# Feed-forward stage of a decoder layer: second products begun ahead of the low-rank sum, its products added behind two batches in separate banks, VectorE's reading of the sum ahead of the next input's cast

### What is the reference?

```
lt = x[:, 1:17, :]; even = lt[:, ::2]; odd = lt[:, 1::2]        # 16 tokens of each batch
m1 = (even[:, :4, :, None] * odd[:, :4, None, :]).reshape(B, 1024, 256)
m2 = (even[:, 4:, :, None] * odd[:, 4:, None, :]).reshape(B, 256, 1024)
h = x @ W1.T + scale * einsum('bsd,bhd->bsh', x, m1) + b1
h = gelu(h)
out = h @ W2.T + scale * einsum('bsh,boh->bso', h, m2) + b2
x = layernorm(x + out)
```

### What was edited?

On TensorE, the first four tiles of the group's first batch are multiplied ahead of the low-rank sum; the low-rank products of two batches follow behind both batches' 24 matmuls each. Every batch of a pair has its own bank: the first pair banks 4 and 5, the second pair 6 and 7, which are also the banks of the hidden tiles 2, 3, 6 and 7, so that tiles 2 and 3 now wait for the previous group's r3. On VectorE, the scaling and splitting of the sum stands ahead of the cast of the next x.

```diff
-            def outputs(g, y):
-                for b in range(2):
-                    out = y_bank[y][0:S, b * E:(b + 1) * E]
-                    ...
-                    if y == 0 and b == 0:
-                        pe.wait_ge(s["tm_low"], g + 1)
-                        pe.wait_ge(s["spread_low"], g + 1)
-                    mm = product(pe, out, [a[:, tok] for a in tmp], ..., False, True)
+            def out(y, b):
+                return m.bank[4 + 2 * y + b][0:S, 0:E], slice((y * 2 + b) * S, (y * 2 + b + 1) * S)
+            def tiles(g, y, b, todo):
+                bank, tok = out(y, b)
+                for t in todo:
+                    if y == 0:
+                        pe.wait_ge(s["h_low"], g * TILES + t + 1)
+                    product(pe, bank, [a[:, t, tok] for a in hT], [a[:, t, :] for a in w2], t == 0, False)
+            def tokens(g, y):
+                if y == 0:
+                    pe.wait_ge(s["tm_low"], g + 1)
+                    pe.wait_ge(s["spread_low"], g + 1)
                 for b in range(2):
+                    bank, tok = out(y, b)
+                    mm = product(pe, bank, [a[:, tok] for a in tmp], ..., False, True)
                 mm.then_inc(s["y_ps"], 1)
 ...
                         after(pe, s["gelu_done"], g * TILES + t + 1 - len(h_bank))
+                        if t in (2, 3):
+                            after(pe, s["r3_done"], 2 * g)
 ...
+                    if isinstance(g, int) and g == 0:
+                        pe.wait_ge(s["w2_low"], 1)
+                    after(pe, s["r3_done"], 2 * g)
+                    tiles(g, 0, 0, range(0, 4))
                     pe.wait_ge(s["odd2_done"], g + 1)
                     ...
                     mm.then_inc(s["t_ps"], 1)
-                    if isinstance(g, int) and g == 0:
-                        pe.wait_ge(s["w2_low"], 1)
-                    after(pe, s["r3_done"], 2 * g)
-                    outputs(g, 0)
+                    tiles(g, 0, 0, range(4, TILES))
+                    tiles(g, 0, 1, range(TILES))
+                    tokens(g, 0)
                 if there(g + 1, N):
                     ...
                 if there(g, N):
-                    outputs(g, 1)
+                    for b in range(2):
+                        tiles(g, 1, b, range(TILES))
+                    tokens(g, 1)
 ...
-                        dve.tensor_tensor(r3[:, 2 * y:2 * y + 2, :], y_bank[y][0:S, :].rearrange("p (b e) -> p b e", b=2),
+                        dve.tensor_tensor(r3[:, 2 * y:2 * y + 2, :], m.psum[0:S, (4 + 2 * y) * 512:(6 + 2 * y) * 512].rearrange("p (b e) -> p b e", b=2)[:, :, 0:E],
 ...
-                if there(g + 1, N):
-                    after(dve, s["h_ps"], (g + 1) * TILES)
-                    after(dve, s["odd2_done"], g + 1)
-                    high(dve, x[0][:, :, :], m.x1T[:, :, bass.ds((g + 1) * FT, FT)]).then_inc(s["xh_done"], 1)
                 if there(g, N):
                     dve.wait_ge(s["t_ps"], g + 1)
                     dve.scalar_tensor_tensor(tm[:, :], t_bank[:, 0:FT], scale[:, 0:1], own_batch[:, :], ALU.mult, ALU.mult).then_inc(s["tm_done"], 1)
                     ...
                     dve.tensor_tensor(tmp[1][:, :], tm[:, :], tmp[0][:, :], ALU.subtract).then_inc(s["tm_low"], 1)
+                if there(g + 1, N):
+                    (the three lines of the next x, unchanged)
```

More of the change, by code:

```diff
@@ L1265, in ffn_phase @@
     h_bank = [m.bank[0], m.bank[1], m.bank[6], m.bank[7]]
-    c_bank, t_bank, y_bank = m.bank[2], m.bank[3], m.bank[4:6]
+    c_bank, t_bank = m.bank[2], m.bank[3]
     N = FGROUPS
@@ L1313, in _ @@
         def _(pe):
-            def outputs(g, y):
-                for b in range(2):
-                    out = y_bank[y][0:S, b * E:(b + 1) * E]
-                    tok = slice((y * 2 + b) * S, (y * 2 + b + 1) * S)
-                    for t in range(TILES):
-                        if y == 0 and b == 0:
-                            pe.wait_ge(s["h_low"], g * TILES + t + 1)
-                        product(pe, out, [a[:, t, tok] for a in hT], [a[:, t, :] for a in w2], t == 0, False)
-                    if y == 0 and b == 0:
-                        pe.wait_ge(s["tm_low"], g + 1)
-                        pe.wait_ge(s["spread_low"], g + 1)
-                    mm = product(pe, out, [a[:, tok] for a in tmp], [a[:, :, :].rearrange("p i n -> p (i n)") for a in spread2], False, True)
+            def out(y, b):
[10 more added lines that the diff above has]
+                    pe.wait_ge(s["spread_low"], g + 1)
+                for b in range(2):
+                    bank, tok = out(y, b)
+                    mm = product(pe, bank, [a[:, tok] for a in tmp], [a[:, :, :].rearrange("p i n -> p (i n)") for a in spread2], False, True)
                 mm.then_inc(s["y_ps"], 1)
@@ L1424, in step @@
                     dve.tensor_tensor(tmp[1][:, :], tm[:, :], tmp[0][:, :], ALU.subtract).then_inc(s["tm_low"], 1)
+                if there(g + 1, N):
+                    after(dve, s["h_ps"], (g + 1) * TILES)
+                    after(dve, s["odd2_done"], g + 1)
+                    high(dve, x[0][:, :, :], m.x1T[:, :, bass.ds((g + 1) * FT, FT)]).then_inc(s["xh_done"], 1)
                 if isinstance(g, int) and g == -1:
```

### What does the profiler show before the change?

One profiled execution on the slowest core, in us unless ns is written; L12 is line 12 of the kernel. 1 busy time (PEld: TensorE's weight loads), 2 busy tenths in 40 slices (PEclk: granted clock), 3 DMA queues, 4 the chain that ended last, 5 costly groups with the idle time before them and its releaser, 6 DMA issues. The chain is left out here.

```text
span 1118.2 us, 28106 instructions
## 1 busy us (share of the span) xinstructions
PE 941.0 (84%) x9336; PEld 775.7 (69%) x9336; DVE 803.9 (72%) x1526; ACT 577.5 (52%) x1188; POOL 604.9 (54%) x665
## 2 busy tenths in 40 slices
PE   3588788888674999999999999999874888998986
PEld 2577787777562677777777777777652777888875
DVE  3588888888647776667777777777744878777775
ACT  0565665655321576667676666776661232233222
POOL 4668867668558655555555555555201644433333
PEclk9699999999875999999999999999995899999999
DMA  4110110100134776666666766666503000000001
GB/s 128 33 26 18 33 33 16 33 16 16 45 87 112 183 180 163 154 159 169 175 166 162 168 166 164 157 164 171 131 3 94 5 4 22 21 21 21 21 16 34
DMA packets 84132, 97.54 MB, mean 87 GB/s; under 512 B 33074, under 2 KB 77172, under 8 KB 80884
## 3 DMA queue, kind: packets, MB, share of 16 engines
q1 hardware_dynamic: 84068, 96.73, 34.1%
HBM read 68.67 MB, written 27.87 MB: 86 GB/s over the span
## 5 line engine op out<-in xcount | busy, mean ns | idle before, releaser
L1122 ACT ACTIVATE PT<-bank 128x448 f32<-128x448 f32 x384 | 206.7, 550 | 141.0 <-PE bank L1006 137.8
L1088 DVE TENSOR_REDUCE nm<-bank 112x1 bf16<-112x375 f32 (+1 forms) x352 | 246.8, 722 | 32.3 <-PE bank L993 30.9
L993 PE MATMUL bank<-KS,QS 126*112 126x375 bf16 x512 | 148.2, 343 | 18.9 <-DVE nm L1088 11.0
L1504 POOL TENSOR_TENSOR hT<-h,hT 128x448 fp32r<-128x448 f32 x64 | 81.7, 1308 | 128.4 <-DVE hT L123 128.4
L1006 PE MATMUL bank<-QS,KS 127*128 127x112 bf16 x1536 | 139.1, 213 | 5.8 <-DMA QS<-mT 3.8
L123 POOL CAST kp<-kf 128x375 bf16<-128x375 f32 x64 | 47.3, 740 | 154.1 <-ACT kf L1157 138.9
L1006 PEld LDWEIGHTS bank<-QS,KS 127*128 127x128 bf16 x1536 | 98.1, 98 | 40.8 <-ACT PT L1122 8.8
L1469 ACT ACTIVATE h<-bank,b 128x448 f32<-128x448 f32 x64 | 40.7, 636 | 123.6 <-PE bank L1344 119.5
L130 PEld LDWEIGHTS bank<-w,hT 128*112 128x112 f32 x768 | 94.3, 177 | 8.5 <-issue 6.0
L130 PE MATMUL bank<-w,hT 128*112 128x256 f32 x768 | 98.8, 285 | 1.3 <-POOL hT L1504 1.3
L971 PE MATMUL bank<-PT,V 128*17 128x112 f32 x3072 | 98.7, 261 | 0.3 <-ACT aT L1127 0.2
(11 more groups left out here) (180 smaller groups left out, 2094.9 us busy)
## 6 DMA issues: line engine op xcount, KB each, us to landing
k_parts<-kp SPq DMA_DIRECT2D x32, 562.5 KB, 4.8
KS<-k_parts SPq DMA_DIRECT2D x32, 562.5 KB, 5.2
KS<-k_parts SPq DMA_DIRECT2D x32, 375.0 KB, 5.9
ctxr<-in_ctxT SPq DMA_DIRECT2D x32, 187.5 KB, 4.3
KS<-k_parts SPq DMA_DIRECT2D x32, 187.5 KB, 6.0
q_parts<-qp SPq DMA_DIRECT2D x16, 336.0 KB, 3.6
QS<-q_parts SPq DMA_DIRECT2D x32, 168.0 KB, 5.7
xT<-in_xT SPq DMA_DIRECT2D x16, 224.0 KB, 2.8
```

Of the source, the lines that this page charges most:

```text
L993: mm = pe.matmul(mx_bank[bank_of(g, h - first)][0:S, 0:SC], QS[kk][jj][0:SHIFT_ROW, h, :], KS[kk][jj][0:SHIFT_ROW, h, :], start=True, stop ...
L1088: dve.tensor_reduce(nm[:, first:first + n], src, AX.X, ALU.max, negate=True).then_inc(s["max_done"], 1)
L1122: act.activation(PT[(j * SLOTS + slot) % RING][:, :], st_bank[slot % 2][:, 0:W], ACT.Exp).then_inc(s["pt_done"], 1)
L1504: pool.tensor_tensor(hT[1][:, t, :], h[:, t, :], hT[0][:, t, :], ALU.subtract).then_inc(s["h_low"], 1)
```

### How fast was the old version?

| | us |
|---|---|
| median of 3 runs | 1119.67 (1118.08 to 1123.19) |
| the profiled execution's own time | 1119.99 |
| its span | 1118.2 |
| TensorE matmul busy | 941.0 (84%) |
| VectorE busy | 803.9 (72%) |
| ScalarE busy | 577.5 (52%) |
| GpSimd busy | 604.9 (54%) |

### Did it help?

Faster: a run takes 1.6% less time than it did.

The changed kernel takes 1101.01 us (median of 4 runs, 1099.58 to 1103.0), the kernel before 1118.88 us (median of 4). The ratio is 0.9841 (95% interval 0.9817 to 0.9865): 17.9 us less.

A forecast was written before the change was run, and what follows sets the result against it. GpSimd's low parts of hT were to bind each feed-forward group at 28.6 us instead of 30.64; 2.0 us in each of seven groups (14.3) and about 0.4 in the last led to 1105.5 us, range 1101.5 to 1112.5.

The forecast's parts named there:

- The wait for the scaled sum goes: Each feed-forward group: TensorE's 2.07 us wait for tmp's low part vanishes, its products starting about 1038.6, TensorE busy until 1042.3.
- The early tiles fill the 0.80 us wait for the last GELU: Ahead of each group's low-rank sum: 12 products needing only the first four tiles, 1.5 us, fill TensorE's 0.80 us wait.
- GpSimd's eight low parts of hT bind there: In each group GpSimd's low parts, ending 16.6 us behind the group's first product, set its length: 28.6 us.
- The odd tokens of the next input come just when TensorE arrives: End of the group's chain: cast near 0.7 us, then 2.23 and 0.73 us, bring them at about 1042.3, with TensorE.
- the sum of 28.6 us: Group length: 16.6 us to GpSimd's last low part, then 0.4, 3.0, 0.9 and 7.65 us.
- Seven groups at 2.0 us: Feed-forward stage: each of seven groups with a next input gets 2.0 us shorter, 14.3 us in all.
- 0.4 us in the last: Last feed-forward group, without a next input: gains about 0.4 us by the first wait, for the last GELU.
- The way to the other side: Next input: cast keeps 1.57 us, GpSimd's subtraction takes 4 to 5, TensorE waits 3 a group; about 1125 us, slower 0.03.

### Why the prediction missed its range, and what its steps came to

The main cause of the measured gain is that one wait left TensorE's path in every group of four batches: 2.07 us for the low part of the scaled low-rank sum, whose subtraction takes VectorE 2.39 us beside GpSimd. Either of two parts of the change takes it away by itself: with the low-rank products moved behind two batches alone a group fell from 30.62 to 28.19 us (the kernel took 1100.2 us), with VectorE's new order alone to 28.62 us (1103.5 us). The full change has 28.74 us a group and 1101.0 us, against 1118.9 before. A group is measured from one product for the next input to the same product a group later.

Point by point:

- **The wait for the scaled sum goes (forecast).** It did: the sum's products started 2.3 us after its low part was there, and the subtraction took 0.62 us instead of 2.39.
- **The early tiles fill the 0.80 us wait for the last GELU.** They did, and in the groups that have a next input they won nothing, which fits the forecast's reading that GpSimd's eight low parts of hT bind there. With the early tiles alone five of six groups stayed at 30.6 us: the 0.80 us came back as a 0.71 us wait for the eighth low part. Taking them out of the full change brought a group from 28.74 to 28.56 us, since they put the low-rank sum, and with it the next input, later: without them the wait for the odd tokens fell from 0.83 to 0.23 us. In the last group, which has no next input, they do save time: its stretch to the end of the span took 42.39 us with them and 42.98 without.
- **The odd tokens of the next input come just when TensorE arrives, at about 28.6 us a group.** This step failed: TensorE stood 0.72 to 0.83 us for them in six of seven groups, 0.23 in the first. By the forecast the sum's products start at 1034.5 (0.7 us later than before), and tokens and TensorE both come at 1042.3, which is 7.8 us behind. Measured in one group, the tokens' product could start at 8.06 us, as GpSimd's subtraction took 2.38 us instead of 2.23, while TensorE was through with both batches at 7.2 us. It was early because GpSimd's eight low parts of hT took 9.9 us where 10.25 had been read, and because 4.10 us of products lay behind them where 4.3 was summed. So the sum of 28.6 us came to 28.8 only by two errors against one another: 0.6 us too much for TensorE's work, nothing for a wait of 0.8. With VectorE's order of before put back in the full change this wait is gone and a group takes 28.14 us. The order and the deferral are not only spare to one another: the two together have 28.56 us a group, the deferral alone 28.19.
- **Seven groups at 2.0 us (forecast), and 0.4 us in the last.** This is the term of the sum that was mis-sized, in the first of the seven. In the traces the stage gave 15.6 us against 14.7: the first group, with the start of the stage, gave 3.5 us, the six behind it 1.88 us each (11.25 in all), the last 0.85. Most of what the first group gave beyond the others, 1.3 of 1.6 us, is TensorE's clock, which the forecast left out. In the kernel before, behind the wait for the scaled sum in that group, TensorE ran at 0.50 of full speed, which is 1.2 of 2.4 GHz: its next 24 products took 3.99 us instead of 2.99, and the stretch from the delayed product to the product for the next input 4.96 us, where a later group has 3.62.

```profile
886.31 0.98 PE L130 MATMUL bank<-spread,tmp 128*112 128x256 f32 x3 [2.05 <-DVE tmp L1424]
...
887.09 3.99 PE L130 MATMUL bank<-w,hT 128*112 128x256 f32 x24
```

  In the rows that follow the columns are the stretch, its length, the busy time of TensorE's products and weight loads, VectorE, ScalarE, GpSimd, the granted clock, the DMA share and GB/s. The kernel before:

```profile
882.00:886.30 4.30, 1.23 (x6) 0.79 (x6) 4.23 (x5) 0.49 (x4) 3.77 (x3) 0.95 0.00 0
886.30:888.30 2.00, 1.99 (x9) 1.99 (x10) 1.77 (x2) 1.52 (x3) 0.00 (x0) 0.50 0.00 0
888.30:891.30 3.00, 3.00 (x24) 3.00 (x23) 0.00 (x0) 0.00 (x0) 0.00 (x0) 0.83 0.02 4
```

  and the changed kernel in the same part of its first group, where the granted clock stays at 1.00:

```profile
874.30:878.00 3.70, 3.08 (x26) 1.49 (x25) 3.63 (x5) 0.00 (x0) 3.70 (x4) 1.00 0.00 0
878.00:883.00 5.00, 4.30 (x35) 3.93 (x33) 4.97 (x4) 0.62 (x4) 3.25 (x2) 1.00 0.00 0
```

  The other kernels agree: the distance from the first group's own product with the odd tokens to that for the second group is 37.5 us before and 37.9 with the early tiles alone, the two kernels that keep the wait, and 33.9 to 34.2 us in the five without it.
- **The range, 1101.5 to 1112.5.** The measured 1101.01 us lie 0.5 us below it and 4.5 below the likeliest time, 1105.5. Of the 4.5 us, 0.9 are the stage's 15.6 against 14.7. The sum taken from 1119.67 gives 1105.0, so the forecast stood 0.5 above its own sum. The kernel before had a median of 1118.88 with its fourth run, 0.8 less than the forecast started from. The last 2.3 us are what the medians differ by (17.9) beyond the stage (15.6); no run shows where they lie, and they are within the measurement's interval, which reaches from 15.1 to 20.5 us. So 0.9 of the 4.5 us are the sum's own, and 3.1 can't be told from the scatter between runs. The range left only 4 us below the likeliest time, although the stages ahead of the change, whose program is the same, differ by more between two runs (their end lay between 844.4 and 855.7 us in seven traces).
- **The way to the other side**, GpSimd's subtraction stretched to 4 to 5 us beside VectorE's work on the even tokens, did not come: it took 2.38 us. The stretched one of the two was VectorE's subtraction, 3.02 us instead of 1.22, where VectorE has time to spare: it waited 1.31 us for TensorE right behind it.

What stays open: the cast of the sum took 0.90 us in the full change, 0.63 before and 0.39 in the kernel with the order alone, and the reason is not shown. The separate banks were not tried without the deferral.

### What carries over to other kernels?

A late operand of a summed product needs no faster producer if the product can be moved behind other work; count what lies between its arrival and its use, and stop at the first remedy that covers it, since the second may put a chain that was in time (here the next input) behind the one that was late: with both a group took 28.56 us, with the move alone 28.19. A gap filled with early work is worth something only if the work behind the gap isn't already waiting for another engine: here the tiles pulled forward came to stand before GpSimd's eighth low part instead. Only in the last group, which has no next input, did they save 0.6 us. And a wait behind which the clock falls costs more than its length: here 1.3 us more, in one group.

### What did the runs show of the hardware?

A two-input subtraction of VectorE in SBUF that meets one of GpSimd ends only behind it in these traces. In the kernel before, GpSimd's subtraction ran from 1037.94 to 1040.17 and VectorE's, begun at 1038.26, ended at 1040.65, 0.48 us behind, 2.39 us long; without company the same one took 0.62 us. With VectorE's order alone changed it took 1.45 us and ended at 1027.60, again 0.48 us behind GpSimd, whose last low part of hT ended at 1027.12. VectorE's subtraction of the even tokens went from 1.22 to 3.02 us in the same way, while GpSimd's own only grew from 2.23 to 2.38.

The Trainium skill, page "SBUF — State Buffer", section "SBUF: two separate sides", has it that a VectorE operation with two SBUF inputs and a GpSimd operation that reads SBUF take a shared pair of ports as an exclusive lock: whichever starts first has it for the whole instruction, and the other one blocks. The trace agrees, GpSimd having started first: 2.39 us are 1.91 us up to GpSimd's end and 0.48 us of its own.

The wait of 2.05 us in the first group, behind two shorter ones for GpSimd (0.48 and 0.87 us), was followed by a granted clock of 0.50; the waits of 2.07 us in the later groups were not, where the clock stayed at 1.00. With the early tiles alone the clock fell in the first group too (0.66 from 885 to 890 us, as before) and in the second (0.71 from 915 to 920 us, behind waits of 0.58 and 2.06 us). In the five kernels without the 2.07 us wait it stayed at 1.00 from 880 to 930 us.
